# First feed-forward of a macaron block: the second half of its tokens sorted by expert into 15 blocks of 128 pairs

## What was changed

Only the first four tiles of the first feed-forward are computed densely. For the other four, each token and its chosen expert make a pair (2 x 512 = 1024 pairs). The pairs are counted by expert with matmuls; each gets a slot in one of 15 blocks of 128 slots; GpSimd scatters the rows (the normed token times W_in, its target row, its gate) to DRAM with eight indirect DMAs, and they are loaded back by blocks. Blocks 0 to 7 belong to experts 0 to 7 and use their weights where they are; blocks 8 to 14 take what is beyond 128, and VectorE copies the weights of the expert found at run time into a ring of four. Each block's rows, times their gates, are sent to the pairs' own rows in DRAM by an indirect DMA; both results of a token are then loaded and added to X. The band is given as a constant instead of being made on VectorE.

```diff
@@ ffn_pe
-            f, CH = F[n], len(CHUNKS[n])
+            f, CH = F[n], n
...
+                    if (n, e) == (1, 5):
+                        pe_count(pe)
...
-                    if c and n == 1:
-
-                        if e >= 5:
-                            attn_pe_project(pe, 2 * (e - 5))
...
+        def pool_scatter(pool):
+            pool.wait_ge(s_rows, 1)
+            pool.wait_ge(s_ids, 2)
+            pool.tensor_copy(h_rows[:, 1, :, 0:P], h_rows[:, 0, :, 0:P]).then_inc(s_ids, 1)
+            pool.wait_ge(s_sorted, 2)
+            pool.wait_ge(s_blank_slots, 16)
+            pool.wait_ge(s_ids, 3)
+            for k in range(2):
+                for t in range(TPC):
+                    pool.indirect_dma_start(out=slots_d, out_offset=bass.IndirectOffsetOnAxis(ap=slot_of[:, k, t:t + 1], axis=0),
+                                            in_=h_rows[:, k, t, :], in_offset=None).then_inc(s_placed, 16)
...
+        def pe_block_up(pe, b):
...
+            for ht in range(HT):
+                hs = slice(P * ht, P * (ht + 1))
+                pe.matmul(o[:, hs], block_weights(b, 0, ht), x_hi, start=(ht == 0), stop=False, skip_group_check=True)
+                pe.matmul(o[:, hs], block_weights(b, 0, ht), x_lo, start=False, stop=False, skip_group_check=True)
+                pe.matmul(o[:, hs], block_weights(b, 1, ht), x_hi, start=False, stop=False, skip_group_check=True)
+                ins = pe.matmul(o[:, hs], b1_pair[:, hs], block_expert[:, b, :], start=False, stop=True,
+                                skip_group_check=True)
+            ins.then_inc(s_bup, 1)
...
+        def pe_block_down(pe, b):
...
+            for ht in range(HT):
...
+                pe.matmul(o, m_h, block_weights(b, 2, ht), start=(ht == 0), stop=False, skip_group_check=True)
+                pe.matmul(o, m_h, block_weights(b, 3, ht), start=False, stop=False, skip_group_check=True)
+                pe.matmul(o, m_l, block_weights(b, 2, ht), start=False, stop=False, skip_group_check=True)
+            pe.matmul(o, block_expert[:, b, :], b2_pair[:], start=False, stop=True,
+                      skip_group_check=True).then_inc(s_bdn, 1)
...
+        def act_block_hi(act, b):
+            act.wait_ge(s_bup, b + 1)
+            wait_mid_free(act, b)
+            act.activation(block_mid(mid_hi, b), bank[b % UP_RING], ACT.Relu).then_inc(s_bhi, 1)
+
+        def act_block_rows(act, b):
+            act.wait_ge(s_bdn, b + 1)
+            act.activation(slots[:, b, 0:P], block_rows(b), ACT.Identity, scale=slots[:, b, P + 1:P + 2]).then_inc(s_beo, 1)
+
+        def dve_block_lo(dve, b):
+            dve.wait_ge(s_bhi, b + 1)
+            wait_mid_free(dve, b)
+            dve.scalar_tensor_tensor(out=block_mid(mid_lo, b), in0=bank[b % UP_RING], scalar=0.0,
+                                     in1=block_mid(mid_hi, b), op0=ALU.max, op1=ALU.subtract).then_inc(s_blo, 1)
+
+        def dve_extra_weights(dve, o):
...
+            if o >= W_RING:
+                dve.wait_ge(s_bdn, FIXED + o + 1 - W_RING)
+            at = dve.value_load(expert_at[0:1, o:o + 1], min_val=0, max_val=(EXPERTS - 1) * HID)
+            dve.tensor_copy(extra_w[:, o % W_RING, :, :], weights[:, :, bass.ds(at, HID)]).then_inc(s_bw, 1)
+
+        def pool_send(pool, b):
+            pool.wait_ge(s_beo, b + 1)
+            pool.indirect_dma_start(out=pairs_d, out_offset=bass.IndirectOffsetOnAxis(ap=slots_i[:, b, P:P + 1], axis=0),
+                                    in_=slots[:, b, 0:P], in_offset=None).then_inc(s_bsent, 16)
+
+        INPUT_BLOCK, PROJECT_BLOCK, PROJECTED = 6, 9, 4
+
+        def blocks_pe(pe):
+            pe_group(pe, 0)
+            for b in range(BLOCKS):
+                pe_block_up(pe, b)
+                g, k = divmod(b, GROUP)
+                if k == 1 and g + 1 < len(s_slots):
+                    pe_group(pe, g + 1)
+                if b >= BLOCK_LAG:
+                    pe_block_down(pe, b - BLOCK_LAG)
+                if b == INPUT_BLOCK:
+                    attn_pe_input(pe, 0)
+                if 0 <= b - PROJECT_BLOCK < PROJECTED:
+                    attn_pe_project(pe, b - PROJECT_BLOCK)
+            for b in range(BLOCKS - BLOCK_LAG, BLOCKS):
+                pe_block_down(pe, b)
...
         def attention_dve(dve):
-            dve.wait_ge(F[1]["added"], 2 * EXPERTS)
+            finish(dve_band(dve))
+            dve.wait_ge(s_pairs, 32)
+            theirs = X[:, THEIRS, :]
+            for k in range(2):
+                finish(gap(dve, dve.tensor_tensor(theirs, theirs, pairs[:, k, :, :], ALU.add)))
             finish(dve_layer_norm(dve, TPC, TPC, a["xn_ready"]))
...
         (SyncE)
+            sp.wait_ge(s_placed, 2 * TPC * 16)
+            for g in range(len(s_slots)):
+                first, last = GROUP * g, min(GROUP * (g + 1), BLOCKS)
+                sp.dma_start(slots[:, first:last, :],
+                             slots_d.rearrange("(b p) n -> p b n", p=P)[:, first:last, :]).then_inc(s_slots[g], 16)
+            sp.wait_ge(s_bsent, (BLOCKS + 1) * 16)
+            for k in range(2):
+                sp.dma_start(pairs[:, k, :, :], pairs_d[CHUNK * k:CHUNK * (k + 1), :].rearrange(
+                    "(t p) d -> p t d", p=P)).then_inc(s_pairs, 16)
```

More of the change, by code:

```diff
@@ L45 @@
 NEWTON_STEPS = 3
+SLOTS = P
+FIXED = EXPERTS
+EXTRA = 2 * CHUNK // SLOTS - 1
+BLOCKS = FIXED + EXTRA
+GROUP = CHUNK // SLOTS
+FILLED = CHUNK // SLOTS - 1
+ROW = P + 2
 MASKED = -1e30
@@ L59, with consts @@
 K1, K1_ALL = columns(("ident", P), ("qlo", 1), ("klo", 1), ("klo0", 1), ("qbias", 1),
-                     ("kbias", 1), ("pad", 1), ("order", EXPERTS), ("head", 4), ("shift", 320), ("neg", P))
+                     ("kbias", 1), ("pad", 1), ("order", EXPERTS), ("head", 4), ("filled", FILLED),
+                     ("before", EXPERTS * EXPERTS), ("first", EXPERTS), ("away", EXPERTS), ("slot", EXTRA),
+                     ("fixed", FIXED), ("expert", 1), ("neg", P), ("band", BAND))
 P1, P1_ALL = columns(("w_in", P), ("w_gate", EXPERTS), ("b_in", 1), ("b_gate", EXPERTS), ("b1", EXPERTS * HT),
                      ("w_out", P), ("b2t", PAIR), ("b_out", P))
-K1_FIRST, P1_FIRST = K1["shift"].start, P1["w_out"].start
+K1_FIRST, P1_FIRST = K1["neg"].start, P1["w_out"].start
 P2, P2_ALL = columns(("bo", P), ("rel", CLIP + 1), ("wv", P),
                      ("wq", GROUPS * P), ("wk", GROUPS * P), ("wo", GROUPS * P))
-def consts(padded):
+def consts(padded, rel):
     import numpy as np
@@ L74, in consts @@
     c[:, K1["ident"]] = np.eye(P)
-    c[p, K1["shift"].start + 160 + p] = 1.0
+    away = P + p[:, None] - np.arange(BAND)[None, :]
+    c[:, K1["band"]] = np.where(away < 0, 1.0, rel[np.clip(away, 0, CLIP)])
     c[:, K1["neg"]] = np.where(p[None, :] > p[:, None], MASKED, 0.0)
@@ L87, in consts, with build @@
     c[p, K1["head"].start + p // 32] = 1.0
+    c[:, K1["filled"]] = SLOTS * np.arange(1, FILLED + 1)
+    e = np.arange(EXPERTS)
+    c[:, K1["before"]] = (SLOTS * 1.0 * (e[None, :] < e[:, None])).reshape(1, -1)
+    c[:, K1["first"]] = SLOTS * e
+    c[:, K1["away"]] = SLOTS * (FIXED - 1) - SLOTS * e
+    c[:, K1["slot"]] = SLOTS * np.arange(EXTRA)[None, :]
+    expert = np.where(p < EXPERTS, p, np.where((p >= LOW_ROWS) & (p < PAIR), p - LOW_ROWS, -1))
+    c[:, K1["fixed"]] = expert[:, None] == e[None, :]
+    c[:, K1["expert"]] = expert[:, None]
     return c
-def build(nc, x, k1, p1, p2, w1, w2, out):
+def build(nc, x, k1, p1, p2, w1, w2, b1r, slots_d, pairs_d, out):
     ctx = ExitStack()
@@ L990, in dve_band, with pe_rows @@
                                                   ALU.mult, ALU.add))
+        COUNT_BANK, ROWS_BANK = 7, 7
+        THEIRS = slice(TPC, 2 * TPC)
+        def pe_rows(pe):
+            wait_bank(pe, ROWS_BANK)
+            for k in range(TPC):
+                ins = pe.matmul(bank[ROWS_BANK][:, P * k:P * (k + 1)], xnT[:, 1, P * k:P * (k + 1)], w_in, start=(k == 0),
+                                stop=True, skip_group_check=True)
+            ins.then_inc(s_pe_sort, 1)
+            reader[ROWS_BANK] = (s_rows, 1)
@@ new lines, in act_rows, with pe_count @@
+        def act_rows(act):
+            act.wait_ge(s_pe_sort, 1)
+            act.activation(h_rows[:, 0, :, 0:P], bank[ROWS_BANK].rearrange("p (t d) -> p t d", d=P),
+                           ACT.Identity).then_inc(s_rows, 1)
+        def pe_count(pe):
+            pe.wait_ge(s_members, 3)
+            wait_bank(pe, COUNT_BANK)
+            counted = bank[COUNT_BANK][:, 0:(TPC + 1) * EXPERTS]
+            pe.matmul(counted, earlier[:], member[:, TPC:, :], start=True, stop=False)
+            for d in range(1, TPC + 1):
+                ins = pe.matmul(counted, every[:], member[:, TPC - d:2 * TPC + 1 - d, :], start=False, stop=(d == TPC))
+            ins.then_inc(s_pe_sort, 1)
+            reader[COUNT_BANK] = (s_sorted, 2)
@@ new lines, in pool_blank @@
+        def pool_blank(pool):
+            pool.memset(slots, 0.0).then_inc(s_blanks, 1)
```

(122 more changed lines are left out.)

303 lines of the change are left out of this document (194 added, 109 removed).

## What the kernel has to compute

```python
def _L0_ffn_ref(x, W_in, b_in, W_gate, b_gate, W1, b1, W2, b2, W_out, b_out):
    h = x @ W_in + b_in
    t = h.reshape(B * S, -1)
    logits = t @ W_gate + b_gate
    probs = jax.nn.softmax(logits, axis=-1)
    topv, topi = jax.lax.top_k(probs, TOP_K)          # TOP_K = 2, N_EXPERTS = 8
    topv = topv / jnp.sum(topv, axis=-1, keepdims=True)
    route = jnp.zeros_like(probs).at[jnp.arange(t.shape[0])[:, None], topi].set(topv)
    mid = jax.nn.relu(jnp.einsum('nd,edh->neh', t, W1) + b1)
    eout = jnp.einsum('neh,ehd->ned', mid, W2) + b2
    moe_out = jnp.einsum('ne,ned->nd', route, eout)
    return moe_out.reshape(B, S, -1) @ W_out + b_out
...
x = L0_attn_x                                          # (4, 1024, 128)
x = x + 0.5 * _L0_ffn_ref(_layernorm(x, axis=-1), ...)
x = x + _L0_attn_ref(_layernorm(x, axis=-1), ...)      # 16 heads, causal
x = x + 0.5 * _L0_ffn_ref(_layernorm(x, axis=-1), ...)
```

## Where the time went without the edit

| what | us |
|---|---|
| time, median of 3 runs | 288.38 (288.21 to 288.5) |
| span of the profiled execution (a time of its own is not on its page) | 264.4 |
| TensorE busy in the span | 250.2 |
| VectorE busy | 224.8 |
| ScalarE busy | 201.1 |
| GpSimd busy | 84.9 |

### One profiled run, no edit

The page is one execution under the profiler, slowest core; times in us unless marked ns, Lnnn a source line. Parts: engine busy times, 40 slices in busy tenths (PEclk is TensorE's granted clock), DMA queues, the critical chain, the costliest instruction groups (busy, mean ns, idle before and its releaser), DMA issues.

```text
span 264.4 us, 7730 instructions; the slowest of 8 cores (263.5 to 264.4 us)
## 1 busy us (share of the span) xinstructions
PE 250.2 (95%) x3014; PEld 188.9 (71%) x3014; DVE 224.8 (85%) x669; ACT 201.1 (76%) x379; POOL 84.9 (32%) x104
## 2 busy tenths in 40 slices
PE   8989999999999999988799989989899999999995
PEld 4567777677777666844467758757567669989995
DVE  3679999988999999998996786789976867988975
ACT  3599999789998999687486664574556779979981
POOL 7124151000060024818888843353261201400000
DMA  5676800000000000000000000000000000000000
GB/s 135 179 212 182 222 13 2 0 2 4 0 2 2 1 2 0 4 0 2 1 0 2 5 2 2 2 0 2 4 0 2 4 2 0 2 2 1 22 0 22
DMA packets 2915, 6.94 MB, mean 26 GB/s; under 512 B 320, under 2 KB 1216, under 8 KB 2880
## 3 DMA queue, kind: packets, MB, share of 16 engines
q1 hardware_dynamic: 2880, 6.45, 8.8%
HBM read 6.19 MB, written 0.26 MB: 24 GB/s over the span
## 4 chain that ended last, share of the span: by engine, by line
PE 75%; DVE 13%; DMA 5%; ACT 4%; issue 2%; SPq 1%; DVEq 0%; ACTq 0%
PE PS L596 8%; PE PS L599 8%; PE PS L598 8%; PE PS L558 7%; PE PS L560 7%; PE PS L559 7%; PE PS L1418 6%; PE PS L1400 5%; DMA stage_km<-w 5%; DVE mxp L1526 4%; PE PS L1403 3%; PE PS L1364 2%; PE PS L364 2%; PE PS L1367 2%; PE PS L1361 2%
## 5 line engine op out<-in xcount | busy, mean ns | idle before, releaser
L720 ACT ACTIVATE shared<-PS,par 128x512 f32<-128x512 f32 (+1 forms) x128 | 72.4, 593 | 7.8 <-PE PS L560 5.5
L839 DVE TENSOR_TENSOR mid_lo<-shared,mid_hi 128x512 bf16<-128x512 f32 (+1 forms) x96 | 67.8, 712 | 6.8 <-ACT mid_hi L727 3.0
L1447 ACT ACTIVATE PT<-PS 128x512 f32<-128x512 f32 x80 | 45.4, 596 | 31.8 <-PE PS L1403 17.7
L596 PE MATMUL PS<-weights,mid_hi 128*128 128x128 bf16 x376 | 64.6, 219 | 0.0
L599 PE MATMUL PS<-weights,mid_lo 128*128 128x128 bf16 x376 | 64.5, 219 | 0.0
L598 PE MATMUL PS<-weights,mid_hi 128*128 128x128 bf16 x376 | 64.5, 219 | 0.0
L723 ACT ACTIVATE mid_hi<-PS,par 128x512 bf16<-128x512 f32 x64 | 46.2, 722 | 0.0
L558 PE MATMUL PS<-t_hi,weights 128*128 128x256 bf16 (+1 forms) x124 | 40.2, 325 | 1.0 <-ACT shared L720 0.7
L559 PE MATMUL PS<-t_lo,weights 128*128 128x256 bf16 (+1 forms) x124 | 40.2, 324 | 0.0
L560 PE MATMUL PS<-t_hi,weights 128*128 128x256 bf16 (+1 forms) x124 | 40.2, 324 | 0.0
L596 PEld LDWEIGHTS PS<-weights,mid_hi 128*128 128x128 bf16 x376 | 36.8, 98 | 2.1
(11 more groups left out here) (194 smaller groups left out, 470.8 us busy)
## 6 DMA issues: line engine op xcount, KB each, us to landing
stage_km<-w SPq DMA_DIRECT2D x6, 512.0 KB, 4.8
stage_km<-w SPq DMA_DIRECT2D x4, 256.0 KB, 4.0
par<-p SPq DMA_DIRECT2D x1, 904.5 KB, 8.2
X<-x SPq DMA_DIRECT2D x2, 256.0 KB, 3.1
c<-k SPq DMA_DIRECT2D x1, 224.0 KB, 4.3
par<-p SPq DMA_DIRECT2D x1, 148.0 KB, 5.2
out<-X SPq DMA_DIRECT2D x1, 128.0 KB, 1.7
out<-X SPq DMA_DIRECT2D x2, 64.0 KB, 1.6
```

The lines of the kernel that those rows point to most:

```text
L596: pe.matmul(o, m_h, w2_hi[:, e, ht, :], start=(ht == 0 and t == 0), stop=False, skip_group_check=True)
L720: act.activation(units_of(n, c, q, ht, ht + 1)[:, 0, :], bank[ht][:, 0:width], ACT.Relu, bias=b1[:, HT * e + ht:HT * e + ht + 1]).then_inc ...
L839: dve.tensor_tensor(lo, units, hi, ALU.subtract).then_inc(f["lo_dve"], 1)
L1447: act.activation(PT[:, i % RING, :, :], bank[4 + i % 2].rearrange("p (j q) -> p j q", j=4), ACT.Exp).then_inc(a["exp_done"], 1)
```

## Forecast, written ahead of the run

TensorE was taken as the bound, VectorE and ScalarE just behind. Block start 71, blocks 32 and way out 6 gave 109 us against 112.5; with the band table's removal 4.5 less: 284 us, range 277 to 292.

## Measured

The edit cost 4.7% of the run time.

| | changed | before | ratio, 95% interval |
|---|---|---|---|
| first measurement | 303.27 us (301.34 to 303.89) | 288.29 us (287.96 to 288.5) | 1.0472 [1.0387, 1.0557] |
| unaltered, measured again | 296.09 us (295.77 to 298.56) | 267.03 us | 1.1095 [1.0997, 1.1194] |

What follows compares the result with a forecast made beforehand.

Steps and rivals of the forecast that it cites:

- The price of a block on TensorE: In the sorted blocks: 16 upward and 13 downward matmuls at 0.056 us, 1.62 us a block, 24.4 us for fifteen.
- VectorE would be no lighter than TensorE's 29 us: In the blocks: fifteen lower parts at 0.7 us, a 5 us norm, projections, seven weight copies at 1 to 1.5 us each.
- Start of the blocks at 71 us: Before the first block: scatters and reload, perhaps 15 us, end near 67 us; turning the first group brings 71.
- 32 us for the blocks: Second four tiles: about 29 us of TensorE, taken as 32 for two close engines and a three-bank ring; dense pass about 46.
- 6 us more on the way out: Between last block and second layer norm: a send, a load and two adds come ahead of the norm, 6 us more.
- The strongest way to be slower: Scatters of 2.5 us and weight copies over 2 us: 5 us before the blocks, blocks 37 us, about 292; slower 0.27.
- The base of the sum: Whole kernel: profile times gave 109 us against 112.5 at the second half's end; 4.5 us less in all, forecast 284.

Runs made afterwards that it cites:

- the later run of 288.38 us: The kernel before, unchanged, run again: 288.38 us, with two cores at 286 us and a mean granted clock of 0.896, six at 264 and 1.000.

## Looking back

### Why the prediction was wrong

It forecast 284 us, 4.5 less than before; the kernel took 303.3 against 288.3, and 296.1 against 267.0 on a chip at the full clock. The main cause of the measured outcome: sorting put a line of handovers between engines and memory where a full TensorE had stood. Between VectorE's last add of the dense half and the end of the second half's work lay 42.6 us against 43.5, where 32 were forecast for the blocks, while the way into it grew by 11.7 us and the way out of it by 16.1. (Counted in TensorE's own order, which has 5.2 us of the second half ahead of that add in the kernel before, the way in grew by about 17 and the second half shrank by about 6.) The largest single pieces that were shown are the wait for scatter and reload in front of the blocks and GpSimd's tensor instructions holding VectorE: without the scatters the kernel took 289.0 us, with the twelve key instructions on ScalarE 290.7, with the attention weights on GpSimd moved 4.3 less than without that move.

- **The price of a block on TensorE (16 and 13 matmuls at 0.056 us): right.** 32 matmuls started in 1.79 us. That VectorE would be no lighter than TensorE's 29 us was nearly so: it is busy 27.3 us of 41.8, 3.6 of them a hold by GpSimd, and a weight copy took 0.7 us where 1 to 1.5 was put down.
- **Start of the blocks at 71 us: it was 84.5. This is one of the steps that failed.** The prediction let GpSimd scatter from 50 us, when it is free. It was idle then, but waited 14.8 us for the slots, which VectorE computes in between its dense work; the first scatter stands at 64.0. Eight scatters at 1.3 us, a load of 5.2 and the turning, high and low part of the first group fill the 20 us to 84. On four of the eight cores TensorE also has gaps of 0.3 to 1.2 us to which the profile puts no wait, and the dense half ends there at 83.3 to 84.0 us; on the other four it ends at 76.2 to 77.7, and the first block still starts only at 81.1 to 82.8, behind a wait of 3.4 to 4.0 us for the slots. So scatter and reload set the start, and the gaps add about 2 us. Without the scatters the dense half ended at 75.8, the first block started at 76.6 and the kernel took 289.0 us, 7.1 less. The other 3.8 us of the dense half (75.8 against 72.0) were not isolated; the trace has TensorE waiting 2.7 us for a layer norm that was moved three experts forward, and a granted clock of 0.63 in the 4 us behind.
- **32 us for the blocks: 41.8. This step failed too.** The sum took the busier engine's total and 3 us, and left out dependences. Two were shown. GpSimd's four instructions on the attention weights held a 4-element VectorE instruction for 3.75 us, and TensorE waited 4.07 for the next low part; moving them gave 4.3 us. Behind that wait TensorE also ran without a gap at a granted clock of 0.60 from 100 to 106 us. The last weight copies stood in the line of high part, low part, copy, product, 3.26 us a block; one block earlier made it 2.2 on average. With both mended the blocks took 35.3 us; what the last 3.3 are was not looked for.
- **6 us more on the way out: 16.1 more. This step failed as well.** With the hold gone from the way out, it was still 8.7 us longer than before, so send, load and adds were put some 2.7 too low. The larger part was not in the sum: missed was that the key instructions on GpSimd, all moved behind its last send, run just then. The band's copy of 128x128 took 6.98 us and ended with them; with the keys on ScalarE it took 0.22, and the kernel 290.7 us, 5.4 less. Moving the copy alone gave nothing (296.6), because the adds were then held for 8.10 us.
- **The strongest way to be slower** (5 us in front of the blocks and 37 us for them, about 292 us) adds up to 294 by its own terms. It priced the scatters at 2.5 us and the copies at over 2; both are cheap (1.3 and 0.7). The direction came about by waits it did not name.
- **The base of the sum.** The profile before has a clock of 1.000 and a span of 264.4, the time was 288.38; the 24 us between them were passed over. By the later run of 288.38 us, whose slow cores had a mean clock of 0.896, they were a lower clock; the clock of the first runs themselves was not recorded. On the chip at the full clock the kernel before ran 21 us faster than at first and the changed one only 7, so the loss is 15 us there and 29 here; that a full TensorE pays for a lower clock and a waiting one hardly does fits this, and was only argued.

The hold of VectorE was seen on instructions that read both inputs from SBUF, or have one fp32 input and their output there (the band's copy; an addition of a constant to 128x4 values took 1.12 us in place of 0.17 beside GpSimd's work on expert weights). One with a PSUM input ran its 0.75 us in the midst of the keys:

```profile
129.69 0.75 DVE L1460 SCALAR_TENSOR_TENSOR Kfull<-pr_hi,c,PS 128x512 bf16<-128x512 bf16 x1 [0.98 <-ACT pr_hi L1437]
```

The Trainium skill ("GPSIMD Engine Reference", 1. Specifications) says that GpSimd shares its SBUF interfaces with VectorE and contends with VectorE instructions in a 2-port mode or with two SBUF inputs. The trace agrees, and here the contention was a full stop: 6.98 us for a copy of 0.22, until the row of GpSimd instructions ended.

The clock behind the wait for the second norm was a false trail. TensorE idle for 12 us was granted 1.2 GHz for the next 10, but 48 matmuls that kept it at 2.4 GHz left the time at 291.6 against 292.0 us: TensorE's clock did not set the pace there, and which engine did was not isolated. With the band's copy and GpSimd's work on the attention weights moved, the keys on ScalarE and the last weight copies earlier, the kernel took 284.2 us, 16 over the kernel before. Cut at VectorE's last add of the dense half, at the last row of the blocks and at the end of the second layer norm, the dense half is 12.5 us longer than before (84.5 against 72.0), the second half 7.3 shorter (36.1 against 43.5), the way out 8.7 longer (13.0 against 4.3) and the rest 1.5 longer, 15.4 in all: the blocks do save time by then, and the two crossings (21.2 us) cost about three times as much. Counted in TensorE's own order, the blocks save 12.5 us and the crossings cost 26.4, twice as much.

### What to carry to other kernels

When work is sorted out of a full engine's path, price first the two crossings, from the last value that the sort needs to the first block, and from the last block to the next use, by their chain; the change pays only if the engine's saved total exceeds both together. Where GpSimd gets work at a new time, look which VectorE instructions with SBUF operands stand beside it, and move the GpSimd work, not the VectorE one. If a profile's span and the time differ by more than a few us, find out at what clock each was taken before subtracting from the time.

### What the runs showed of the hardware that was not expected

- A VectorE instruction held by GpSimd's tensor instructions can wait for a whole row of them, not for one: 12.0 us of keys made a copy of 0.22 us last 6.98 and adds of 1.42 last 8.10, each until the row ended. It is not always so: between two GpSimd instructions of 1.16 and 1.04 us (13.64 and 14.74) one VectorE instruction with two SBUF inputs came through as the first of them ended, 0.36 us in place of 0.19, and the next, 0.94 in place of 0.18, was held by the second.
- Late in and just after the row of eight indirect scatters (64.0 to 74.3 us), TensorE had gaps of 0.3 to 1.2 us, between 69 and 77 us, in front of matmuls to which the profile puts no wait; they were gone without the scatters. In one run they came on the four cores of one die and not on the other four.
- A run of the kernel before had two cores of a die at a clock of 0.896 and 286 us while the other two of it stayed at 1.000 and 264; another had all four cores of a die at 0.860 to 0.866 and 288 to 291 us.
